# Attention and expert layer on one core: residual rows rebuilt from the input, quotients moved from GpSimd to VectorE, and a reordered opening

### What is the reference?

```python
x = L0_attn_x                                   # (8, 1024, 256)
xn = _layernorm(x)
x = x + attn(xn) + ffn(xn)

# attn(x):  D=256, 16 heads of 16
xn = (x - mu) * rsqrt(var + 1e-5) * ln_w + ln_b
q, k, v = proj(Wq, bq), proj(Wk, bk), proj(Wv, bv)
q, k = _apply_rope(q, cos, sin), _apply_rope(k, cos, sin)
attn = softmax(q @ k.T / sqrt(16), axis=-1)
return x + (attn @ v) @ Wo.T + bo

# ffn(x):   8 experts, inner width 512
affinity = softmax(x @ gate_w, axis=-1)
gating, index = top_k(affinity.T, 256)          # per batch and expert
h = silu(x_sel @ Wg) * (x_sel @ Wu)
x_out = zeros_like(x).at[b_idx, index].add((h @ Wd) * gating)
```

### Which lines change?

The residual rows are no longer formed on GpSimd and written to `out`. VectorE keeps rstd + 1 (`grown`) and -mean * rstd (`offset`) of each row, x is loaded again into `base`, and VectorE forms x * grown + bo (`widen`) and adds the offset with the projected attention output. The product of attention sums and reciprocals goes from one GpSimd operation for each half to one VectorE operation for each quarter. Loads of x wait for the first normalization instead of a store. In the attention stages, parts of the norms and the quarter splits sit in other cycles.

In the opening, the second half of x is loaded at the start into a spare buffer, eight PSUM banks are cycled instead of four, ScalarE empties the banks of the x and Q/K jobs and squares Q and K, the V jobs stand before the Q/K jobs of the second half, the first stack is loaded in two halves of columns, Q is stored as soon as it is split, and four memsets over 128 partitions replace eight over 32. The diff, cut:

```diff
+    late_x, late_xn = (probs[1][:, i:i + 2, :].rearrange("p i (t n) -> p (i t) n", n=D) for i in (0, 2))
+    late_z = probs[2][:, 0:2, :].rearrange("p i (t n) -> p (i t) n", n=D)
...
-    FIRST_JOBS = (("x", 0, 0), ("x", 0, 1), ("z", 0, 0), ("z", 0, 1), ("logits", 0),
-                  ("qk", 0, 0), ("qk", 0, 1), ("qk", 0, 2), ("qk", 0, 3),
-                  ("x", 1, 0), ("x", 1, 1), ("z", 1, 0), ("z", 1, 1), ("square", 0), ("logits", 1),
-                  ("qk", 1, 0), ("qk", 1, 1), ("qk", 1, 2), ("qk", 1, 3),
-                  ("v", 0), ("v", 1), ("v", 2), ("square", 1), ("v", 3), ("peak",))
+    FIRST_JOBS = (("x", 0, 0), ("x", 0, 1), ("z", 0, 0), ("z", 0, 1), ("logits", 0), ("qk", 0, 0), ("qk", 0, 1),
+                  ("x", 1, 0), ("x", 1, 1), ("z", 1, 0), ("z", 1, 1), ("qk", 0, 2), ("qk", 0, 3), ("logits", 1),
+                  ("square", 0), ("v", 0), ("v", 1), ("v", 2), ("v", 3),
+                  ("qk", 1, 0), ("qk", 1, 1), ("qk", 1, 2), ("qk", 1, 3), ("square", 1), ("peak",))
...
+    def by_act(job):
+        return job[0] in ("x", "qk")
...
-    FIRST_BANKS = (side[:, :], score[0][:, 0, :], score[0][:, 1, :], score[1][:, 0, :])
+    FIRST_BANKS = tuple(score[i][:, w, :] for i in range(RING) for w in range(2)) + (o_ps[:, :], side[:, :])
...
-    SPLIT_CYCLE = (6, 7, 17, 18)
+    SPLIT_CYCLE = (7, 8, 17, 18)
...
-        def load_stack(b, hg):
+        def load_stack(b, hg, th=None):
             par = hg % 2
+            cols = slice(0, S) if th is None else slice(th * HALF, (th + 1) * HALF)
+            loaded = early_in if th == 0 else stack_in[par]
...
-            hold(sp, base_out, 2 * DMA * (d + 1))
             hold(sp, y_out, 2 * DMA * d)
-            rows = out[bass.ds(d * S, S), :].rearrange("(t p) n -> p t n", p=P)
+            rows = x[bass.ds(d * S, S), :].rearrange("(t p) n -> p t n", p=P)
...
-        sp.wait_ge(ones_set, 8)
-        store_parts(0, 0)
-        store_parts(0, 1)
-        first_stack(0)
+        sp.wait_ge(ones_set, 4)
+        for th in range(2):
+            sp.wait_ge(q_ready, th + 1)
+            store_part(0, th, 0)
+            sp.wait_ge(parts_ready, th + 1)
+            store_part(0, th, 1)
+            sp.wait_ge(parts_out, (th + 1) * PARTS_DMA)
+            load_stack(0, 0, th)
...
+        pool.dma_start(late_x, x[HALF:S, :].rearrange("(t p) n -> p t n", p=P)).then_inc(late_x_in, DMA)
...
-            hold(pool, base_out, DMA * (2 * n + th))
+            hold(pool, xn_ready, 2 * n + th)
...
-        def base_rows(n, th):
+            pool_a.end()
+        def store_xn(n, th):
+            hold(pool, xn_ready, 2 * n + th + 1)
             out_rows = xn_dram[bass.ds(n * S + th * HALF, HALF), :].rearrange("(t p) n -> p t n", p=P)
-            pool.dma_start(out_rows, xn[:, :, :]).then_inc(xn_out, DMA)
-            pool_a.mark(pool.tensor_tensor(xin[:, :, :], xin[:, :, :], xn[:, :, :], ALU.add))
-            pool_a.settle(pool, hold)
-            for t in range(HT):
-                last = pool.tensor_tensor(xin[:, t, :], xin[:, t, :], bo_sb[:, :], ALU.add)
-            pool_a.mark(last)
-            pool_a.settle(pool, hold)
-            to = out[bass.ds(n * S + th * HALF, HALF), :].rearrange("(t p) n -> p t n", p=P)
-            pool.dma_start(to, xin[:, :, :]).then_inc(base_out, DMA)
-            pool_a.end()
...
-        def divide(d, qh):
-            hold(pool, sums_in, (2 * d + qh + 1) * 2 * DC * DMA)
-            pool.tensor_tensor(num[:, :, :], num[:, :, :], rec[:, :, :], ALU.mult).then_inc(divided, 1)
...
         def attend(b, nxt, prev):
             if nxt is not None:
-                load_x(nxt, 0)
                 deviations(nxt, 0)
+                load_x(nxt, 1)
+                store_xn(nxt, 0)
             set_v(b, 1)
-            if prev is not None:
-                divide(prev, 0)
             if nxt is not None:
-                base_rows(nxt, 0)
-                load_x(nxt, 1)
                 deviations(nxt, 1)
-            if prev is not None:
-                divide(prev, 1)
+                store_xn(nxt, 1)
             set_v(b, 2)
             if nxt is not None:
-                base_rows(nxt, 1)
                 squares(nxt, 0)
             set_v(b, 3)
             if nxt is not None:
                 squares(nxt, 1)
+                if nxt + 1 < NB:
+                    load_x(nxt + 1, 0)
                 hold(pool, side_free, jobs_of(b).done(("v", KT // 2 - 1)))
                 set_v(nxt, 0)
...
-        router(first_jobs, 0)
-        router(first_jobs, 1)
+        act.wait_ge(const_in, CONSTS * DMA)
+        for job in FIRST_JOBS:
+            bank = FIRST_BANKS[first_jobs.offset[job] % len(FIRST_BANKS)]
+            if by_act(job):
+                act.wait_ge(side_full, first_jobs.done(job))
+            if job[0] == "x":
+                act.copy(xnT[:, job[2], :], bank).then_inc(act_free, 1)
+            elif job[0] == "qk":
+                k, bias = job[2], (bq_sb, bk_sb)[job[2] // 2][:, job[2] % 2:job[2] % 2 + 1]
+                if job[1] == 1 and k == 0:
+                    act.wait_ge(parts_ready, 1)
+                    act.wait_ge(side_full, first_jobs.done(("square", 0)))
+                act.activation(square[k][:, :], bank, ACT.Square, bias=bias).then_inc(square_set, 1)
+                act.activation(qk[:, k, :], bank, ACT.Identity, bias=bias).then_inc(act_free, 1)
+            elif job[0] == "logits":
+                router(first_jobs, job[1])
         act.wait_ge(weights_split, 1)
...
+            kept = (slice(None), n % KEPT, slice(th * HT, (th + 1) * HT))
+            dve.tensor_scalar(grown[kept], rstd1[:, :], 1.0, None, ALU.add)
+            dve.scalar_tensor_tensor(offset[kept], mv1[:, :, 0], -1.0, rstd1[:, :], ALU.mult, ALU.mult)
+            if u > 1:
+                dve.wait_ge(xn_out, DMA * u)
+            to, of = (late_xn, late_x) if u == 1 else (xn, xin)
+            scaled(to, of, mv1, rstd1, xn_ready)
...
+        def widen(d, t):
+            dve.scalar_tensor_tensor(base[:, t, :], base[:, t, :], grown[:, d % KEPT, t:t + 1], bo_sb[:, :],
+                                     ALU.mult, ALU.add)
         def add_base(bank, d, quarter):
-            if quarter == 0:
-                dve.wait_ge(base_in, (d + 1) * DMA)
-            rows = base[:, 2 * quarter:2 * quarter + 2, :]
-            dve.tensor_tensor(rows, bank.rearrange("p (t n) -> p t n", t=2), rows, ALU.add).then_inc(side_free, 1)
+            for i in range(2):
+                t = 2 * quarter + i
+                last = dve.scalar_tensor_tensor(base[:, t, :], bank[:, i * D:(i + 1) * D],
+                                                offset[:, d % KEPT, t:t + 1], base[:, t, :], ALU.add, ALU.add)
+            last.then_inc(side_free, 1)
...
-                dve.wait_ge(divided, 2 * d + quarter // 2 + 1)
+                dve.wait_ge(sums_in, (2 * d + quarter // 2 + 1) * 2 * DC * DMA)
+            for t in range(2 * quarter, 2 * quarter + 2):
+                widen(d, t)
+            dve_d.mark(dve.tensor_tensor(num[:, :, cols], num[:, :, cols], rec[:, :, cols], ALU.mult))
...
-                    if c == 9:
+                    if c == 6:
                         norm1(nxt, 1)
-                    elif c == 10:
+                    elif c == 9:
                         norm2(nxt, 1)
-                    elif c in (1, 12):
-                        norm3(nxt, c // 12)
+                    elif c in (1, 10):
+                        norm3(nxt, c // 10)
...
         for i in range(2):
-            for w in range(LANES):
-                rows = slice(w * LANE + LANE // 2, (w + 1) * LANE)
-                dve.memset(k_stack[i][rows, :, :].bitcast(F32), 1.0).then_inc(ones_set, 1)
-                dve.memset(q_stack[i][rows, :, :].bitcast(F32), 0.0).then_inc(ones_set, 1)
+            dve.memset(k_stack[i][:, :, :].bitcast(F32), 1.0).then_inc(ones_set, 1)
+            dve.memset(q_stack[i][:, :, :].bitcast(F32), 0.0).then_inc(ones_set, 1)
...
-        norm3(0, 0)
+        norm1(0, 1)
         dve.wait_ge(const_in, CONSTS * DMA)
         dve.tensor_copy(heads_bf[:, :], heads_sb[:, :]).then_inc(heads_set, 1)
         dve.wait_ge(zeros_set, 2)
-        for k, job in enumerate(FIRST_JOBS):
-            if job == ("peak",):
-                for i in range(2):
-                    value_peak(first_jobs, i)
-            take(first_jobs, job, 0, None, FIRST_BANKS[k % len(FIRST_BANKS)])
-            if job[0] == "qk" and job[2] % 2 == 1:
-                th, s = job[1], job[2] // 2
-                products(first_jobs, th, s)
-                rotary(s)
-                split(0, th, s)
-            if job[0] == "qk" and job[2] == 0:
-                affinities(0, job[1])
-            if job in (("logits", 0), ("qk", 0, 0), ("qk", 0, 2)):
-                (norm1, norm2, norm3)[(("logits", 0), ("qk", 0, 0), ("qk", 0, 2)).index(job)](0, 1)
+        dve_a.start(0, 2)
+        norm3(0, 0)
+        def first(*job):
```

(148 more changed lines are left out.)

32 lines of the change are left out of this document (10 added, 22 removed).

### Where does the old version spend its time?

The page is one execution under the profiler, slowest core; times in us unless marked ns, Lnnn a source line. Parts: engine busy times, 40 slices in busy tenths (PEclk is TensorE's granted clock), DMA queues, the critical chain, the costliest instruction groups (busy, mean ns, idle before and its releaser), DMA issues.

```text
span 1879.2 us, 28867 instructions
## 1 busy us (share of the span) xinstructions
PE 1730.0 (92%) x11240; PEld 1008.4 (54%) x11240; DVE 1088.3 (58%) x1910; ACT 1184.7 (63%) x1390; POOL 664.6 (35%) x599
## 2 busy tenths in 40 slices
PE   2459999999999999999999999889999999999997
PEld 2323434444443343443443443325888888888886
DVE  8856556655655655755746754874555555554543
ACT  0048887888788888788889778996333333333332
POOL 3332133133212312412413311003755655656653
PEclk9769999999999999999999999999999999999999
DMA  3173366458447635646547446534534434434332
GB/s 97 67 158 66 88 159 140 97 142 156 112 112 160 135 100 150 139 104 158 127 106 167 88 101 152 124 55 144 123 63 96 85 67 97 77 72 99 57 58 33
DMA packets 115250, 203.42 MB, mean 108 GB/s; under 512 B 21008, under 2 KB 59280, under 8 KB 115088
## 3 DMA queue, kind: packets, MB, share of 16 engines
q1 hardware_dynamic: 83600, 142.48, 34.4%
q0 software_dynamic: 31488, 58.74, 15.3%
HBM read 116.22 MB, written 84.93 MB: 107 GB/s over the span
## 4 chain that ended last, share of the span: by engine, by line
PE 86%; DVE 7%; ACT 3%; DMA 1%; issue 1%; POOL 1%; SPq 0%; ACTq 0%; DVEq 0%
PE o_ps L908 25%; PE score L971 19%; PE score L894 17%; PE side L788 5%; PE score L983 5%; DVE rot L1097 3%; ACT probs L737 3%; PE o_ps L983 3%; PE side L798 2%; PE side L824 2%; PE side L983 2%; PE side L772 2%; PE score L958 1%; PE side L779 1%; DMA k_stack<-k_parts 1%
## 5 line engine op out<-in xcount | busy, mean ns | idle before, releaser
L737 ACT ACTIVATE probs<-score 128x1024 f32<-128x1024 f32 x1024 | 979.4, 1027 | 229.4 <-PE score L894 229.1
L908 PE MATMUL o_ps<-probs,v_ones 128*32 128x512 f32 x4096 | 509.9, 617 | 0.0
L894 PE MATMUL score<-q_stack,k_stack 50*128 50x512 f32 x2048 | 401.7, 461 | 49.6 <-ACT probs L737 40.0
L894 PEld LDWEIGHTS score<-q_stack,k_stack 50*128 50x128 f32 x2048 | 165.7, 188 | 367.4 <-ACT probs L737 293.4
L721 ACT ACTIVATE probs<-score 128x512 f32<-128x512 f32 x128 | 76.5, 598 | 333.5 <-PE score L971 333.5
L638 POOL DMA_INDIRECT out<-probs,rot x128 | 203.3, 1588 | 182.3 <-DVE probs L1243 152.6
L908 PEld LDWEIGHTS o_ps<-probs,v_ones 128*32 128x32 f32 x4096 | 108.3, 110 | 239.8 <-issue 163.3
L611 POOL TENSOR_TENSOR square<-qk 128x512 bf16<-128x512 f32 x64 | 88.2, 1406 | 370.0 <-DVE qk L1103 370.0
L1228 DVE TENSOR_TENSOR probs<-score,probs 128x512 f32<-128x512 f32 x128 | 88.5, 691 | 209.9 <-PE score L971 181.0
L971 PE MATMUL score<-parts,q_stack 128*128 128x512 f32 x640 | 158.6, 390 | 0.0
L627 POOL DMA_INDIRECT qk<-xn_rows,rot x128 | 134.0, 1047 | 38.3 <-issue 29.0
(11 more groups left out here) (217 smaller groups left out, 2699.0 us busy)
## 6 DMA issues: line engine op xcount, KB each, us to landing
q_parts<-parts SPq DMA_DIRECT2D x16, 1024.0 KB, 4.3
k_parts<-parts SPq DMA_DIRECT2D x16, 1024.0 KB, 6.9
q_stack<-q_parts SPq DMA_DIRECT2D x64, 256.0 KB, 7.4
k_stack<-k_parts SPq DMA_DIRECT2D x64, 256.0 KB, 9.5
xin<-in_x POOLq DMA_DIRECT2D x16, 512.0 KB, 6.4
xn_rows<-xn POOLq DMA_DIRECT2D x16, 512.0 KB, 4.3
out<-xin POOLq DMA_DIRECT2D x16, 512.0 KB, 3.8
q_stack<-q_parts SPq DMA_DIRECT2D x64, 128.0 KB, 8.1
```

Source lines behind the costliest of these rows:

```text
L737: act.activation(probs[probs_of(s)][:, 2 * i:2 * i + 2, :], score[ring_of(p)][:, :, :], ACT.Exp, scale=SCALE).then_inc(exp_done, 1)
L894: last = pe.matmul(score[ring_of(p)][:, w, :], k_stack[par][rows, i, kt * P:(kt + 1) * P], q_stack[par][rows, i, qh * HALF:(qh + 1) * HALF ...
L908: last = pe.matmul(o_ps[j * KEYS_W:(j + 1) * KEYS_W, :], v_ones[par][:, kt, j, :], probs[probs_of(s)][:, j, :], start=kt == 0, stop=kt == ...
```

### How fast was the old version?

| | before |
|---|---|
| median of 3 runs (lowest, highest) | 1882.37 us (1878.55, 1883.5) |
| profiled execution, its time | 1881.0 us |
| profiled execution, span | 1879.2 us |
| granted TensorE clock, mean | 0.969 of full |
| busy TensorE / VectorE / ScalarE / GpSimd | 92% / 58% / 63% / 35% |
| DMA moved | 203.42 MB |

### What was expected?

It took the opening as bound by VectorE and round trips, the attention stages by TensorE. Opening terms of 34 us were counted as 28, the attention stages as 7: 1882 - 28 - 7 = 1847 us, range 1834 to 1862.

### Faster or slower?

Faster: a run takes 2.9% less time than it did.

| | before | after |
|---|---|---|
| median (lowest, highest) | 1881.78 us (1878.55, 1883.5) | 1826.55 us (1824.53, 1827.94) |
| ratio to before, 95% interval | | 0.9708 (0.9691 to 0.9724) |
| profiled span | 1879.2 us | 1826.1 us |
| first score matmul of batch 0 starts at | 118.1 us | 80.8 us |
| from there to the first gate matmul of the expert stage | 1175.0 us | 1158.3 us |

The kernel became 55.2 us faster. Between the two profiled executions, 53.1 us apart, 37.4 us come from the opening, 16.7 us from the attention stages, and the expert stage gives 1.0 us back.

The account below looks back on a forecast made before the run.

Parts of the forecast that it names:

- A discount for TensorE's clock: Opening: TensorE's order (V, then the last Q/K jobs) at half clock may take some back, so 34 us became 28.
- the tail of the opening: End of the opening: the last stack load, 15 us in all, halves its bytes, worth 5 us.
- squares and contention: Opening: GpSimd's squares and TensorE jobs queued behind them vanish, about 13 us; VectorE's z and rotation without GpSimd, 4 us.
- the wait for the second half's store and load of x: Opening: the second half no longer waits for GpSimd's additions, the 3.38 us store and the load of x; no gain given.
- Drains: Opening: eight Q/K drains and four x drains move to ScalarE, 9 us.
- Memsets: Opening: four of eight memsets of 1.76 us go, with their issue gaps about 9 us.
- V drains and value peak ahead of the split: Opening: four V drains and one value peak now stand before the last split, costing 6 us.
- Largest miss: the attention stages: Attention stages: of TensorE's 15.0 us in seven waits at the x drain, 7 us come back.
- VectorE has room in the attention stages: Attention stages: VectorE gains about 6 us of work for each batch, but has some 70 idle.
- The feared wait of TensorE ahead of the output projections: Attention stages: added VectorE work costs about 5 us in each of seven; with a 25 us opening, 1892 us; slower 0.02.

### Why was the prediction wrong: the right places, 20 us too small?

The prediction said 1847 us; the kernel took 1826.55 us against 1881.78 us before. It named both places of the gain and no other, but counted 28 us in the opening, where the first scores came 37.4 us earlier, and 7 us in the attention stages, which became 16.7 us shorter in the profile.

**Main cause of the outcome.** About two thirds of the gain is the opening: the first scores start at 80.8 us instead of 118.1 us. VectorE and the round trips behind it set that time, and the change took work off VectorE. Up to the last split of K, VectorE was busy for 80.8 of 95.4 us before and for 59.7 of 69.1 us now: 21.1 us less work and 5.2 us less idle time. From there to the first scores the transfers took 11.1 us less. By the traces the work that went is 8.5 us of x and Q/K drains, 7.1 us of memsets, and 9.5 us by which the z scaling, the rotation and the splits ran shorter (27.2 us instead of 36.7 us); 4.7 us of V drains and a value peak came ahead of the split. What became shorter had run beside GpSimd in the kernel before; there these groups took, from 0 to 118 us:

```profile
L1028 DVE TENSOR_SCALAR z<-xn,mv,rstd 128x256 f32<-128x256 f32 x8 | 7.0, 932 | 1.5 <-POOL rstd L584 1.5
L1151 DVE TENSOR_TENSOR parts<-qk,parts 128x1024 fp32r<-128x1024 f32 x4 | 6.3, 1584 | 0.1
```

The same eight z scalings take 3.0 us now, the four splits 4.9 us. Three parts of the change were put back alone. With the squares on GpSimd, TensorE's norm job and all projections behind it waited for 15.4 us, the first scores came 13.2 us later and the kernel took 1840.53 us; the splits beside the squares took 1.94 us again instead of 1.23 us, while for the z scaling and the rotation of the opening GpSimd's part is read from the traces alone. With the first stack in one load they came 5.8 us later; with the drains on VectorE, 5.4 us later. The memsets, the eight banks and the early load of x were not put back. The other third of the gain is GpSimd's unloading in the attention stages.

**A discount for TensorE's clock that was not due.** The terms of the opening added up to 34 us, and 6 us were taken off because TensorE might run its V and last Q/K jobs at half clock. They ran between 40 and 54 us, at a granted clock of 1.00 (2.4 GHz), with a matmul of 512 columns every 0.23 us. In the kernel before the clock was 0.68 from 45 to 65 us, a stretch in which TensorE had only 6.8 us of work; with the eight banks and V ahead it was busy for 26.9 of the 30 us from 25 to 55 us. The discount took the clock of the old order for that of the new one. The Trainium skill's page TensorE: Matmul & The Clock Gate (Part 1: The HAM clock gate) has the array's clock follow how busy it has been recently. By that rule, the trace agrees: in the changed kernel the clock fell to 0.58 from 55 to 65 us and to 0.50 from 65 to 75 us, where TensorE worked 0.6 and 1.0 us.

**Term too small: the tail of the opening.** Five us were counted for halving the last stack load. The halving measured 5.8 us, so that was right. What was missing is that two transfers had run beside this tail and no longer do: the K store took 6.51 us with the Q store beside it and 4.22 us alone, and the whole stack load took 11.79 us after its last issue with 512 KB of x beside it and 9.15 us without. From the last split to the first scores the time fell from 22.7 to 11.6 us, 11.1 us against 5.

**Two misses that nearly cancel: squares and contention.** Up to the last split 29 us were counted before the discount and 26.2 us gained, but this is partly luck. The squares and the TensorE jobs behind them were put at 13 us, the whole stretch from 66 to 79 us. For most of it VectorE had other work that is still there. It waited for TensorE only twice, 4.7 us in all (longest waits of VectorE in the kernel before, from 20 to 118 us: total us, times, longest us; of the two for the load of x only one of 0.8 us lies ahead of the last split):

```profile
DVE stats L1019 <- DMA xin<-in_x: 6.1, 2, 5.3
...
DVE qk L1088 <- PE score L788: 2.3, 1, 2.3
DVE lg_max L1068 <- PE score L779: 2.3, 1, 2.3
```

The 13.2 us of the run with the squares back on GpSimd are their price in the new order, where the V jobs stand behind the norm job; that they match the 13 us is chance. In the other direction, 4 us were counted for z and rotation without GpSimd beside them, and VectorE's z scaling, rotation and splits became 9.5 us shorter. The end of the wait for the second half's store and load of x, which the prediction named without a figure of its own, was worth those 0.8 us.

**Terms that were about right.** Drains: 9 us counted, 8.5 us of VectorE's work gone, 5.4 us measured by putting them back. Memsets: 9 us counted; VectorE's first statistics start 9.0 us earlier and the weight split behind them 7.4 us, since it now waits for the last weight load and ScalarE's copies, which end at 13.0 us. V drains and value peak ahead of the split: 6 us counted, 4.7 us measured.

**Largest miss: the attention stages.** The prediction saw the 15.0 us in which TensorE waited, seven times, for the x drain, and took half of it. All of it went: the changed kernel has no such wait, and its stages took 16.7 us less. Three other runs with the same code in these stages took 1158.4, 1153.4 and 1149.7 us there against the 1158.3 us of the change's profile, so against the one profile of the kernel before (1175.0 us) 16.7 us is the low end of some 17 to 25 us. The reason is the one named, less GpSimd work beside VectorE. Four rotary products took 8.0 us beside GpSimd's products and additions and take about 2.5 us without them; with 5 us less ahead of it, a wait of 2.1 us does not stay half. Putting back one portion of GpSimd work that nobody uses (two 128x1024 products and four 128x256 additions in each stage, half of what GpSimd gave up) together with the old places of the norms of the second half (one to three cycles later) brought the wait back at 22.6 us, and the time to 1854.28 us. The old places alone, without that work, brought no wait and 1828.15 us. So GpSimd's unloading is the cause, and moving the norms is not needed for it. Whether that helps beside GpSimd work stays open: with the same portion and the norms in their new places the kernel took 1847.19 us, from two runs near 1838 us and two near 1856 us. The portion put back cost more than the 15 us that GpSimd's own work had cost in the kernel before, so its exact size is not reproduced.

The page SBUF — State Buffer of the Trainium skill (Who interferes with whom) says that a VectorE instruction with two SBUF inputs contends with a GpSimd instruction that reads SBUF, and that the port pair which the two engines share is an exclusive lock. By that rule, the trace agrees: in the kernel before, a product of 0.68 us that began 0.2 us behind a GpSimd product of 2.37 us took 2.71 us, and ended 0.6 us after it.

**What held.** VectorE has room in the attention stages, though less than was said: it idled for 59 us a stage in the kernel before ((1175.0 - 699.7) / 8), not some 70. It gained the widening (0.476 us each), the offset additions and the quotients, and its busy time there still fell from 699.7 to 685.7 us, because its rotary products and z scaling got shorter. The feared wait of TensorE ahead of the output projections did not come in any stage. The expert stage moved by 1.0 us only.

### What carries over to other kernels?

Ask of each GpSimd operation which VectorE operation runs beside it and who waits for that one: here some 10 us of GpSimd work in a stage, off the critical path by itself, held up TensorE by 2 us. When an opening or a tail is estimated, list what else the DMA queues and TensorE's order carry in the same stretch, before and after, and read TensorE's clock from how dense its work will be rather than from the old stretch. A wait goes entirely when the chain ahead of it shrinks by more than the wait (here 5 us against 2.1 us); counting half of it needs a reason. And a stretch between two operations of the busy engine is not a wait: count only the time in which that engine stood idle (4.7 of 13 us here).

### What did the runs show of the hardware?

- In the run with one portion of GpSimd work put back and the second half's norms in their old, later places, one VectorE product of 128x512 with both inputs in SBUF, 0.68 us by itself, took 6.2 us beside three GpSimd instructions that followed one another without a gap (two products of 2.38 us and a copy of 0.62 us). It did not get in between them; the row below is that single product (duration in ns, start in us):

```profile
L1160 DVE TENSOR_TENSOR rot<-qk,sin_sb x1: 6195/6195/6195, 283.3 to 283.3; 128x512 f32<-128x512 f32 x1
```

  The GpSimd additions of 128x256 behind them, 0.7 to 1.2 us each, let VectorE in between: the two products beside those took 1.2 us each.
- A wait of TensorE can cost more than itself, and need not. Behind the wait of 3.3 us that ended at 292.4 us, in the run with one portion of GpSimd work and late norms, the granted clock of the next four us was 0.59. Behind one of 2.3 us, in the run with the same portion and early norms, it was 0.64; in the kernel before it stayed at 1.00 behind a wait of 2.3 us.

```profile
288.00:292.00 4.00, 1.11 (x12) 0.30 (x4) 4.00 (x4) 2.73 (x3) 3.92 (x4) 0.98 1.03 175
292.00:296.00 4.00, 3.62 (x14) 2.22 (x18) 4.00 (x9) 0.15 (x1) 1.00 (x2) 0.59 1.00 190
```

- The profile's granted clock is not the pace of the first matmuls. In the changed kernel it reads 1.00 from 15 to 55 us, but matmuls of 512 columns began every 0.43 us from 29 to 32 us and every 0.23 us from 35 us on.
- By the medians, two portions of GpSimd work in one place (each of two 128x1024 products and four 128x256 additions a stage) cost 46 us with the norms in their new places and 55 us with them in their old ones, one portion 21 and 28 us. By the ratios to the kernel before it is 47, 56, 21 and 24 us.
